# A two-layer network: the experts' first rows and constants prepared in gated attention's last batch, and its second output sums in four banks

### What is the reference?

```python
def _layernorm(x, axis=-1, eps=1e-05):
    m = jnp.mean(x, axis=axis, keepdims=True)
    v = jnp.var(x, axis=axis, keepdims=True)
    return (x - m) / jnp.sqrt(v + eps)
...
    def _L0_attn_ref(x, ln_scale, ln_bias, W_hidden, b_hidden, W_qk, b_qk, os_weight, os_bias, W_out, b_out):
...
        n = x.shape[1]
        mu = jnp.mean(x, axis=-1, keepdims=True)
        var = jnp.mean(jnp.square(x - mu), axis=-1, keepdims=True)
        xn = (x - mu) / jnp.sqrt(var + EPS) * ln_scale + ln_bias
        hid = jax.nn.silu(xn @ W_hidden + b_hidden)
        v, gate = (hid[..., :HID], hid[..., HID:])
        qk = jax.nn.silu(xn @ W_qk + b_qk)
        qk2 = qk[..., None, :] * os_weight + os_bias
        q, k = (qk2[..., 0, :], qk2[..., 1, :])
        sim = jnp.einsum('bid,bjd->bij', q, k) / n
        attn = jnp.square(jax.nn.relu(sim))
        out = jnp.einsum('bij,bjd->bid', attn, v)
        out = out * gate
        return out @ W_out + b_out

    def _L0_ffn_ref(x, router_w, router_b, w1, b1, w2, b2, sw1, sb1, sw2, sb2):
...
        xf = x.reshape(-1, d_)
        probs = jax.nn.softmax(xf @ router_w + router_b, axis=-1)
        tw, ti = jax.lax.top_k(probs, K)
        tw = tw / jnp.sum(tw, axis=-1, keepdims=True)

        def body(acc, p):
            W1, B1, W2, B2, e = p
            h = jax.nn.silu(xf @ W1 + B1) @ W2 + B2
            cw = jnp.sum(jnp.where(ti == e, tw, 0.0), axis=-1)
            return (acc + cw[:, None] * h, None)
        routed, _ = jax.lax.scan(body, jnp.zeros_like(xf), (w1, b1, w2, b2, jnp.arange(w1.shape[0])))
...
    x = L0_attn_x
...
    h = _layernorm(x, axis=-1) * (1 + ca) + sa
    x = x + ga * _L0_attn_ref(h, L0_attn_ln_scale, L0_attn_ln_bias, L0_attn_W_hidden, L0_attn_b_hidden, L0_attn_W_qk, L0_attn_b_qk, L0_attn_os_weight, L0_attn_os_bias, L0_attn_W_out, L0_attn_b_out)
    h = _layernorm(x, axis=-1) * (1 + cb) + sb
    x = x + gb * _L0_ffn_ref(h, L0_ffn_router_w, L0_ffn_router_b, L0_ffn_w1, L0_ffn_b1, L0_ffn_w2, L0_ffn_b2, L0_ffn_sw1, L0_ffn_sb1, L0_ffn_sw2, L0_ffn_sb2)
```

### What does the change do?

At each batch boundary of gated attention the second projection writes its four tiles into four banks (the two score banks and two of the output banks), with the tile loop inside the loop over the 4 parts of the hidden width, and no longer through the shared banks. The next scores and sums wait for the biases instead. VectorE does the statistics and the variance of the next normalisation ahead of those biases, and GpSimd its power ahead of its adds. `q_tmp` and `k_tmp` now lie in `og_tmp`. In the last batch, SyncE loads the experts' first 512 rows, constants and three pieces of weights, VectorE takes the rows' statistics after step 3 and normalises them after step 6, and the experts' stage leaves all of that out. `ProjectInputs` is the same class, moved up.

```diff
-    def __init__(self, room, name, loads, weights, staging, identity=None):
+    def __init__(self, room, name, loads, weights, staging, identity=None, landed=None):
...
-        self.landed = [room.sem(f"{name}_landed{n}") for n in range(len(staging))]
+        self.landed = landed or [room.sem(f"{name}_landed{n}") for n in range(len(staging))]
...
+class ExpertInputs:
+
+
...
+    def __init__(self, nc, ctx, project, mod_cols_d, w):
+        self.room = room = Room(nc, ctx, "ei")
+        sb = room.sb
+        self.x, slots = project.x, [project.staging[:, n] for n in range(self.STAGED)]
+        self.ident = sb("ident", [P, P])
+        self.w_r, self.b1 = sb("w_r", [P, KT, self.EXPERTS]), sb("b1", [P, self.HIDDEN])
+        self.shared_b2, self.router_b = sb("shared_b2", [P, 2, KT]), sb("router_b", [P, self.EXPERTS])
+        self.mod = sb("mod", [P, MOD // P - SHIFT_B * KT, BATCH])
+        self.columns, self.moments = sb("columns", [P, 7, CT]), sb("moments", [P, CT, 2])
+        self.top = sb("top", [P, CT, self.TOP])
+        self.stats = self.top[:, :, 0:6]
+        self.small = Loading(room, "small", [
+            (self.w_r[:], w["router_w"].rearrange("(k p) n -> p k n", p=P)), (self.b1[:], w["b1_cols"]),
+            (self.shared_b2[:], w["sb2_cols"]), (self.router_b[:], w["router_b"].partition_broadcast(P)),
+            (self.mod[:], mod_cols_d[:, 0, SHIFT_B * KT:])], [], [], self.ident[:])
+        self.landed = [room.sem(f"landed{n}") for n in range(self.STAGED)]
+        columns = [slice(g * self.GROUP * P, (g + 1) * self.GROUP * P) for g in range(2)]
+        of_first = lambda slot: slot.rearrange("p (k n) -> p k n", k=KT)
+        self.pieces = [(of_first(slots[0]), w["sw1"][:, columns[0]].rearrange("(k p) n -> p k n", p=P)),
+                       (slots[1].rearrange("p (m n) -> p m n", n=DIM),
+                        w["sw2"][columns[0]].rearrange("(m p) n -> p m n", p=P)),
+                       (of_first(slots[2]), w["sw1"][:, columns[1]].rearrange("(k p) n -> p k n", p=P))]
+        self.x_in, self.var_ready, self.rstd_ready, self.rows_ready = (
+            room.counter(n) for n in ("x_in", "var_ready", "rstd_ready", "rows_ready"))
+
+    def load(self, sp, x_ga):
+        sp.dma_start(self.x[:], x_ga.rearrange("(c t p) n -> c p t n", t=CT, p=P)[0]).then_inc(self.x_in, 16)
+        self.small.small(sp)
+        for n, (slot, source) in enumerate(self.pieces):
+            sp.dma_start(slot, source).then_inc(self.landed[n], 16)
+
+
+def stage_gated_attention(nc, x_in, x_out, w, experts):
...
-        q_tmp, k_tmp = sb("q_tmp", [P, CHUNK]), sb("k_tmp", [P, CHUNK])
...
+        q_tmp, k_tmp = og_tmp[:, 0], og_tmp[:, 1]
...
+        y1_ps = [bank[:, 0:DIM] for bank in (score_ps[0], score_ps[1], o_ps[0], o_ps[1])]
...
                 pe.wait_ge(xt_ready, at(trip, CHUNKS * KT, u - T0 + 1))
             elif u < G0:
                 pe.wait_ge(qk_ready, at(trip, CHUNKS, u - QK0 + 1))
-                pe.wait_ge(y_biased[1], at(trip, CT, 0))
             elif u < V0:
...
                     sp.dma_start(x_res[:], src_res[trip]).then_inc(x_res_in, 16)
+                    if last:
+                        experts.load(sp, x_out)
...
                 def trip_of(trip, first, last):
                     if not first:
+                        if not last:
+                            rsqrt(trip + 1, 1)
                         gate_and_add(trip - 1, 1)
                     pool.wait_ge(x_ready, at(trip, TILES, 0))
                     pool.tensor_tensor(mark[:], power[:, 0:1], power[:, 0:1], ALU.mult).then_inc(marked, 1)
                     pool.tensor_copy(gate_now[:], mod[:, trip, GATE_A]).then_inc(gate_copied, 1)
                     pool.wait_ge(gate_copied, at(trip, 1, 1))
                     pool.wait_ge(marked, at(trip, 1, 1))
-                    if not last:
+                    if first:
                         rsqrt(trip + 1, 1)
                     pool.wait_ge(x_res_in, at(trip, 16, 16))
-                    if not last:
+                    if last:
+                        experts.small.gpsimd(pool)
+                        pool.wait_ge(experts.var_ready, at(0, 1, 1))
+                        pool.tensor_tensor(experts.columns[:, 1], experts.columns[:, 0], power[:, 0:CT],
+                                           ALU.pow).then_inc(experts.rstd_ready, 1)
+                    else:
                         rsqrt(trip + 1, 2)
                     gate_and_add(trip, 0)
...
-                def project(batch, c, trip):
+                def project(trip):
 
                     for t in range(CT):
-                        if c == 0:
-                            shared_free(pe, trip, Y0 + t)
-                        elif t >= 2:
-                            pe.wait_ge(y_biased[1], at(batch, CT, t - 1))
-                        elif trip is None:
-                            pe.wait_ge(y_biased[0], at(batch, CT, CT))
-                        else:
-                            pe.wait_ge(qk_ready, at(trip, CHUNKS, t + 1))
+                        shared_free(pe, trip, Y0 + t)
                         for m in range(HT):
                             if t == 0:
-                                pe.wait_ge(og_ready, at(batch, CHUNKS * HT, HT * c + m + 1))
+                                pe.wait_ge(og_ready, at(trip, CHUNKS * HT, m + 1))
                             mm = product3(pe, shared_ps[t % 2][:, 0:DIM],
                                           cut(og, slice(None), m, slice(t * P, (t + 1) * P)),
                                           cut(w_out, slice(None), m), m == 0, m == HT - 1)
-                        mm.then_inc(y_full1 if c else shared_full, 1)
+                        mm.then_inc(shared_full, 1)
+
+                def project_second(batch):
+
+                    pe.wait_ge(relu_ready, at(batch, STEPS, STEPS))
+                    pe.wait_ge(og_scaled, at(batch, CHUNKS * HT, HT + 2))
+                    for m in range(HT):
+                        pe.wait_ge(og_ready, at(batch, CHUNKS * HT, HT + m + 1))
+                        for t in range(CT):
+                            mm = product3(pe, y1_ps[t], cut(og, slice(None), m, slice(t * P, (t + 1) * P)),
+                                          cut(w_out, slice(None), m), m == 0, m == HT - 1)
+                            if m == HT - 1:
+                                mm.then_inc(y_full1, 1)
...
                     if not first:
-                        project(trip - 1, 1, trip)
+                        project_second(trip - 1)
...
                     def scores(s):
                         c, j = divmod(s, TILES)
                         pe.wait_ge(qk_split, at(trip, CHUNKS, max(c, j // CT) + 1))
+                        if s < 2:
+                            pe.wait_ge(y_biased[1], at(trip, CT, 0))
...
                         for m in range(HT):
+                            if s == 0 and m < 2:
+                                pe.wait_ge(y_biased[1], at(trip, CT, 0))
                             if j == 0 and c > 0:
...
                         if s == TILES + 1:
-                            project(trip, 0, trip)
+                            project(trip)
                 trips(pe, trip_of)
-                project(BATCH - 1, 1, None)
+                project_second(BATCH - 1)
...
+                def expert_rows():
+
+                    x, stats, moments = experts.x, experts.stats, experts.moments
+                    var, rstd, scratch = (experts.columns[:, n] for n in range(3))
+
+                    def statistics():
+                        vec.wait_ge(experts.x_in, at(0, 16, 16))
+                        for t in range(CT):
+                            vec.bn_stats(stats[:, t], x[:, t]).then_inc(vec_step, step.one())
+                        step.wait()
+                        for t in range(CT):
+                            vec.bn_aggr(moments[:, t], stats[:, t]).then_inc(vec_step, step.one())
+                        step.wait()
+                        vec.tensor_scalar(var, moments[:, :, 1], EPS, None, ALU.add).then_inc(experts.var_ready, 1)
+
+                    def normalised():
+                        vec.wait_ge(experts.rstd_ready, at(0, 1, 1))
+                        newton_rsqrt(vec, step, rstd, var, scratch)
+                        step.wait()
+                        for t in range(CT):
+                            ins = vec.tensor_scalar(x[:, t], x[:, t], moments[:, t, 0:1], rstd[:, t:t + 1],
+                                                    ALU.subtract, ALU.mult)
+                        ins.then_inc(experts.rows_ready, 1)
+
+                    return statistics, normalised
+
...
                             vec.wait_ge(shared_full, at(batch, USES, Y0 + t + 1))
                         vec.wait_ge(x_ready, at(batch, TILES, max(0, n - 1)))
-                        vec.tensor_tensor(y_tmp[:, n % 2], shared_ps[t % 2][:, 0:DIM], out_bias[:],
```

(121 more changed lines are left out.)

### Where does the old version spend its time?

How to read it: one execution, slowest core, us unless ns; L and a number is a source line. 1 busy time by engine, 2 the same in 40 slices (tenths; PEclk the granted TensorE clock), 3 DMA queues, 4 the chain that set the end, 5 groups by cost and what they waited for, 6 DMA issues and landing times.

```text
span 3213.2 us, 54871 instructions
## 1 busy us (share of the span) xinstructions
PE 3066.5 (95%) x18392; PEld 2539.7 (79%) x18392; DVE 2252.7 (70%) x4871; ACT 1301.5 (41%) x1844; POOL 836.0 (26%) x822
## 2 busy tenths in 40 slices
PE   6998988999999999998899999999999999999997
PEld 5777766787787787787588888888888888889896
DVE  6687647777677677768666666666666666667887
ACT  2444424332232232226344444444444444444564
POOL 1111110000000000013034344434434434445444
PEclk9999998999999999999899999999999999999998
DMA  3001005433233233245200000000000000011110
GB/s 126 20 25 35 26 24 155 120 96 95 83 96 95 84 97 95 84 122 170 78 18 20 20 15 20 20 16 18 20 18 16 20 20 15 20 36 60 35 58 27
DMA packets 144846, 178.05 MB, mean 55 GB/s; under 512 B 33110, under 2 KB 87354, under 8 KB 144700
## 3 DMA queue, kind: packets, MB, share of 16 engines
q1 hardware_dynamic: 143980, 175.77, 18.2%
q10 hardware_dynamic: 720, 0.40, 0.1%
HBM read 145.54 MB, written 30.54 MB: 55 GB/s over the span
## 4 chain that ended last, share of the span: by engine, by line
PE 43%; DVE 5%; issue 1%; ACT 1%; POOL 1%; DVEq 0%; ACTq 0%; POOLq 0%
PE at_out L2479 27%; PE at_score L2506 7%; PE at_max L2496 6%; DVE at_half_max L2841 3%; ACT pi_staging L2680 1%; DVE at_bias_scratch L2997 1%; POOL pi_x L2335 0%; POOL ai_values L2339 0%; PE at_score L127 0%; PE at_score L128 0%; PE at_score L129 0%; DVE tl_a_rows_lo L2906 0%; PE at_max L2521 0%; PE at_score L2387 0%; PE at_max L127 0%
## 5 line engine op out<-in xcount | busy, mean ns | idle before, releaser
L2479 PEld LDWEIGHTS at_out<-ai_values,at_prob 128*128 128x128 f32 x8192 | 998.1, 191 | 74.9 <-issue 1.8
L2479 PE MATMUL at_out<-ai_values,at_prob 128*128 (+1 forms) x8192 | 1013.2, 275 | 0.0
L2841 DVE TENSOR_REDUCE at_half_max<-at_max 128x1 f32<-128x512 f32 x1024 | 659.2, 686 | 393.1 <-PE at_max L2496 387.2
L2622 ACT ACTIVATE at_prob<-at_score 128x1024 f32<-128x1024 f32 x512 | 524.2, 1024 | 691.9 <-PE at_score L2506 691.8
L1245 ACT ACTIVATE moe_hidden<-moe_hidden,moe_b 128x512 f32<-128x512 f32 x320 | 220.2, 690 | 648.2 <-PE moe_hidden L129 557.5
L2496 PE MATMUL at_max<-ai_k_stacks,ai_q_stacks 96*128 96x512 bf16 x1024 | 324.7, 386 | 11.6 <-DVE at_half_max L2841 3.3
L2289 POOL TENSOR_TENSOR at_product<-at_mixed,at_weight 128x1024 f32<-128x1024 f32 x64 | 123.5, 1930 | 709.9 <-DVE at_weight L2833 709.9
L2506 PE MATMUL at_score<-ai_q_stacks,ai_k_stacks 120*128 120x512 bf16 x1024 | 307.3, 381 | 0.4 <-ACT at_prob L2622 0.4
L1457 DVE TENSOR_TENSOR moe_hidden<-moe_hidden,moe_spread 128x512 f32<-128x512 f32 x256 | 176.7, 690 | 138.2 <-ACT moe_hidden L1245 126.6
L127 PE MATMUL moe_hidden<-moe_x_t_hi,moe_w_hi 128*128 128x512 f32 x640 | 256.9, 401 | 11.6 <-ACT moe_hidden L1245 6.4
L127 PE MATMUL moe_y<-moe_scaled_hi,moe_w_hi 128*128 128x512 f32 x640 | 255.0, 398 | 4.4 <-DVE moe_scaled_lo L1463 4.4
(11 more groups left out here) (510 smaller groups left out, 5005.8 us busy)
## 6 DMA issues: line engine op xcount, KB each, us to landing
moe_spread<-expert_weights_dram SPq DMA_DIRECT2D x512, 128.0 KB, 2.9
parts_dram<-pj_parts SPq DMA_DIRECT2D x16, 768.0 KB, 3.7
ai_q_stacks<-parts_dram SPq DMA_DIRECT2D x384, 32.0 KB, 1.7
ai_k_stacks<-parts_dram SPq DMA_DIRECT2D x384, 32.0 KB, 1.7
pi_x<-x_ga_dram SPq DMA_DIRECT2D x16, 512.0 KB, 4.1
pi_staging<-in_moe_w_dram SPq DMA_DIRECT2D x16, 512.0 KB, 4.5
gw_x_ln<-in_x_dram SPq DMA_DIRECT2D x4, 1024.0 KB, 6.7
ga_x_res<-in_x_dram SPq DMA_DIRECT2D x4, 1024.0 KB, 5.4
```

The source lines that it names most:

```text
L2479: mm = pe.matmul(mix_bank[:, place:place + V_USED], prob[head.half][:, j, t * P:(t + 1) * P], values[:, b * TILES + j, 0:V_USED], start=(j ...
L2622: act.activation(prob[scoring.half][:, t], score_ps[t % 2][:], ACT.Exp).then_inc(prob_ready, 1)
L2841: vec.tensor_reduce(half_max[:, t, half:half + 1], max_ps[half][:], X_AXIS, ALU.max).then_inc(max_read, 1)
```

### How fast was the old version?

| | |
|---|---|
| time before, median of 3 runs | 3214.36 us (3210.94 to 3215.91) |
| the profiled execution: its own time, its span | 3215.12 us, 3213.2 us |
| PE (TensorE) busy | 3066.5 us, 95% |
| DVE (VectorE) busy | 2252.7 us, 70% |
| ACT (ScalarE) busy | 1301.5 us, 41% |
| POOL (GpSimd) busy | 836.0 us, 26% |
| gated attention and the experts' start | up to about 476 us, then from there |

### Faster or slower?

The edit saved 0.51% of the run time.

| | before | after |
|---|---|---|
| median of 5 runs | 3212.86 us (3210.32 to 3215.91) | 3195.44 us (3194.06 to 3197.36) |
| profiled execution, span | 3213.2 us | 3193.6 us |

The ratio is 0.9949, 95% interval 0.9936 to 0.9962: faster by 0.5%, and the interval leaves out 1 (the medians alone give 0.9946). Between the medians lie 17.4 us, where 23.5 us were forecast.

The account below looks back on a forecast made before the run. TensorE was taken to bound gated attention except at batch boundaries and the step into the experts. Boundaries 4.7 + 4.7 + 5.0 = 14.4, step 9.6, last sums minus 0.5: 3214.4 - 23.5 = 3191 us, range 3185 to 3200.

Parts of the forecast that it names:

- the step into the experts: From gated attention into the experts' stage: with rows normalised and weights landed, first transposes start near 476.2, 9.6 us earlier.
- Boundaries, TensorE: At batch boundaries: second projection starts where the queries end, its 48 matmuls take 5.7 us, gates start 5.0 us earlier.
- Boundaries, VectorE: First two of three batch boundaries: the phase behind waits for VectorE, which gains about 4.7 us at each.
- The last sums: Last batch's end: the sums come together and GpSimd, about 1.5 us a tile, starts them later, costing 0.5 us.
- VectorE's added work in the last batch: Last batch of gated attention: VectorE's added 4.5 us fit its idle 2 us a step.
- The other side: Boundaries and experts' start: TensorE stands at first scores until VectorE frees banks, clock stays low; 3222 us; slower 0.02.

### Why was the prediction right in its direction and its boundaries, and too high at the step into the experts?

**The main cause of the gain: the batch boundaries.** With the four banks and the earlier statistics alone, and the experts' inputs still loaded at the start of their stage, the kernel took 3201.12 us against 3215.22, a ratio of 0.9957 (0.9942 to 0.9972): 14.1 us less. With the experts' preparation alone it took 3211.0 us, 4.2 us less than before. The two add up to 18.3 us. The whole change gave 17.4 us by the first medians (3212.86 and 3195.44) and 19.6 us between the two profiled spans (3213.2 and 3193.6), so nothing large is missing and about three quarters come from the boundaries.

**Boundaries, TensorE: right.** At each boundary between batches the second output projection stands between the query and the gate products. The prediction had the second projection start where the queries end, run 5.7 us and bring the gate products 5.0 us forward. In the trace after the change it starts, at the last boundary, at 356.63, directly behind the queries, and the gates start at 362.38, 5.75 us later. Before, TensorE stood 2.64 us ahead of this projection, ran its first 15 matmuls at 0.22 us in place of 0.12, and waited 0.61 us behind it. That longer time of a matmul is a matter of the clock: in the 3.34 us behind that stand the granted clock was 0.51, the lower of its two levels (1.2 GHz), and after the change it was 1.00 through the whole projection. So of the 5.0 us the two waits are 3.25 and the clock about 1.5. What TensorE waited for was the reading of the two shared banks, by ScalarE and by VectorE. The new order of the loops has a part in it too: with the four banks and the tile loop outside, the first tile would want the last part of the hidden width 1.1 us after 356.63, and its low half was ready only at 359.52. By these rows such a kernel would stand about 1.8 us, an estimate, as none was run. The Trainium skill, Perfetto Trace Analysis, section Matmuls, says that independent groups of matmuls should rotate through different PSUM banks, so that reading one overlaps the next group's matmuls; the two waits of 2.64 and 0.61 us that are gone agree.

**Boundaries, VectorE: right, and needed.** The prediction said that in the first two boundaries VectorE sets the gain, at 4.7 us each, and TensorE in the third, at 5.0. The value tiles, for which TensorE waits next behind each boundary, gained 4.3, 4.8 and 5.2 us. Two other profiled kernels had the same boundaries, one with TensorE's first increments moved and one with the experts' inputs loaded late. Their first and second value tiles lay up to 0.8 us further ahead of the kernel before, their third only 13.1 and 13.7 us in place of 14.3. In the 12 us behind the second boundary's first value tile the granted clock was 0.71 and 0.72 in them and 0.84 in the changed kernel. So the 5.2 us of the third boundary is in part a lucky execution, and the sum is good to about 1 us. With the statistics, the variance and the power put back behind the query halves the three gave 1.4, 2.2 and 4.7 us, and TensorE's wait for the value tiles behind the second boundary was 9.2 us, against 6.5 in the changed kernel and 5.4 before. Without VectorE's gain most of TensorE's would have been lost in that wait.

**The last sums: right, against the old form at the full clock.** The last batch's sums in the four banks were to cost 0.5 us, since all four come together and GpSimd takes 1.5 us a tile. From the first scaled output (459.47 before, 445.21 after) to the last store (472.63, 459.08) it was 13.16 us and became 13.87: 0.7 us more. With the old boundaries and the experts' preparation kept it was 14.44 us, as the granted clock was 0.52 in 3.3 us of the projection; so the loss holds only where the old form ran at the full clock. The boundaries less this make 13.55 us at the store, where 13.9 were forecast.

**VectorE's added work in the last batch: right.** From the first value tile to the first scaled output of the second chunk it was 67.54 us before (391.93 to 459.47) and 67.55 us after (377.66 to 445.21). With the preparation of the experts left out it was 67.55 us too (378.20 to 445.75). The statistics and the normalised rows cost nothing there.

**The step into the experts: the term was mis-sized, 9.6 us forecast, 5.0 measured.** The prediction let the first transposes start as soon as the stage starts, because rows and weights were there. They started at 467.20, 4.9 us after VectorE's first work in the stage. TensorE begins this stage with increments of counters, which the timelines and the waits leave out and a query for their source line shows: 31 of them, the first at 462.3 and the last at 466.9 us. Before there were 35, from 476.0 to 481.2 us, while TensorE waited for x and its normalisation until 485.78; a wait of 15.46 us put down to VectorE hid them. They stood in the trace of the kernel before, 5.3 us from the stage's start, and the prediction did not look for them. Once that wait was gone, they were what TensorE did last. With these increments moved behind TensorE's last projection, where it has nothing to do, the transposes started 0.11 us behind ScalarE's first work in the stage and 3.38 us behind the last store, in place of 8.12. That is 4.74 us for 31 increments, and with it the step from the store to the transposes is 9.8 us shorter than before, the term of the prediction. The kernel's time does not show as much: that kernel took 3193.78 us, 1.7 us less than the changed one, in another set of runs. The step of the prediction that failed is thus "rows and weights are ready, so TensorE starts": it counted what TensorE waits for, and left out what its own stream does first. The Trainium skill, Trainium Architecture — The Big Picture, section Inside one NeuronCore, says that each engine has its own instruction stream; the trace agrees, as VectorE and ScalarE began their work at 462.3 while TensorE's own increments ran until 466.9 and its first matmul came at 467.20.

**The sum.** Forecast: 14.4 + 9.6 - 0.5 = 23.5 us. By the traces: 14.3 + 5.0 - 0.7 = 18.6 us at the first transposes, 17.4 us between the medians and 19.6 us between the profiled spans. The difference is within what the runs of one kernel differ by (5.6 us from the lowest to the highest before, 3.3 us after). The forecast of 3191 us also started from 3214.4 us, the median of three runs, where five gave 3212.86. So the time came out 4.4 us above the forecast, while the gain was 6.1 us short: part of the closeness is luck.

**The other side.** Scores held back by the biases and a low clock through every boundary were the strongest way to a slower kernel. No wait of TensorE for the biases shows at its boundaries after the change. The granted clock still falls behind the first two: in the 12 us from their first value tile it was 0.80 and 0.84, against 0.74 and 0.86 before, so the change did not bring this about. Between the last store and the experts' first products it was 0.50, against 0.54 before, so the step runs almost wholly at the lower level (1.2 GHz) in both kernels.

### What carries over to other kernels?

Before a wait is counted as gained, read in the source what the engine's own stream does between the start of the stage and its first listed instruction, and ask the trace for that source line: the timelines here leave counter increments out, and a long wait hides them until it is removed. Put such increments where the engine is idle anyway. When a change frees one engine, look which other engine ends the wait behind it, and move that one's work too: here the banks alone were worth 1.4 and 2.2 us a boundary where VectorE ended the wait, and 4.3 and 4.8 us with its statistics, and GpSimd's power, moved ahead of the biases.

### What did the hardware show that was not expected?

An increment of a counter by TensorE as an instruction of its own takes 0.051 us in the trace, but one starts only every 0.153 us (31 from 462.3 to 466.9 us, 35 from 476.0 to 481.2 in the kernel before). Taking 31 of them away brought the first matmul 4.74 us forward, the same 0.153 us each. That is more than a matmul of 256 columns, which came every 0.12 us in the same kernel at the full clock.
